# Self-attention scores on Trainium2: the four row groups of the array taken in turn, or one bank finished before the next

## The edit

The two outer loops of the score matmuls change places. Before, they went over the groups of heads outside and the row groups inside; now all eight matmuls of one row group, which fill one bank, come one behind the other, and then those of the next. The mask matmuls ahead of them stay as they were. `score_full[r]` is signalled after the last matmul of bank `r`, as before.

```diff
-            for g in range(GROUPS):
-                for r in range(ROWS):
-                    rows = slice(r * QH, (r + 1) * QH)
+            for r in range(ROWS):
+                rows = slice(r * QH, (r + 1) * QH)
+                for g in range(GROUPS):
                     for b in range(2):
                         at = p * P + b * SEQ
                         ins = pe.matmul(score[r][b * SEQ:(b + 1) * SEQ, g * P:(g + 1) * P],
                                         qT[rows, g, at:at + SEQ], kT[m % 2][rows, g, :, at:at + SEQ],
                                         start=False, stop=g == GROUPS - 1)
-                    if g == GROUPS - 1:
-                        ins.then_inc(score_full[r], 1)
+                ins.then_inc(score_full[r], 1)
```

## The computation

```python
q = (x @ Wq.T + bq).reshape(b, l, h, hd).transpose(0, 2, 1, 3)
k = (x @ Wk.T + bk).reshape(b, l, h, hd).transpose(0, 2, 1, 3)
v = (x @ Wv.T + bv).reshape(b, l, h, hd).transpose(0, 2, 1, 3)
scores = jnp.einsum('bhqd,bhkd->bhqk', q, k) / math.sqrt(hd)
scores = jnp.where(causal, scores, -jnp.inf)
att = jax.nn.softmax(scores, axis=-1)
out = jnp.einsum('bhqk,bhkd->bhqd', att, v)
```

## The kernel as it stood

| | before |
|---|---|
| time, median of 3 runs | 849.53 us (849.37 to 850.82) |
| the profiled execution's own time | 854.11 us |
| its span | 852.4 us |
| TensorE (PE) busy | 786.8 us, 92% |
| VectorE (DVE) busy | 511.4 us, 60% |
| ScalarE (ACT) busy | 424.9 us, 50% |
| GpSimd (POOL) busy | 317.6 us, 37% |
| mean granted TensorE clock | 0.972 |
| first and last start of the score matmuls | 35.3 and 294.9 us |

### Profiler output for the unedited kernel

One profiled execution on the slowest core, in us unless ns is written; L12 is line 12 of the kernel. 1 busy time (PEld: TensorE's weight loads), 2 busy tenths in 40 slices (PEclk: granted clock), 3 DMA queues, 4 the chain that ended last, 5 costly groups with the idle time before them and its releaser, 6 DMA issues. The chain is left out here.

```text
span 852.4 us, 32095 instructions
## 1 busy us (share of the span) xinstructions
PE 786.8 (92%) x13706; PEld 653.6 (77%) x13706; DVE 511.4 (60%) x1088; ACT 424.9 (50%) x841; POOL 317.6 (37%) x393
## 2 busy tenths in 40 slices
PE   4799999999999887999999999996999999999996
PEld 4788887888888565777777777773888998998894
DVE  5477777778886683666666666651563463453342
ACT  2645453554454345877777777863422321421320
POOL 2253233442333431522422422313443643552462
PEclk9899999999999898999999999999899999999999
DMA  7102102023101014123223223220501210220110
GB/s 273 48 2 76 52 26 74 3 77 111 52 27 38 27 55 160 63 80 105 62 84 101 62 81 104 87 87 17 198 29 47 74 51 23 74 74 0 50 50 25
DMA packets 31454, 58.07 MB, mean 68 GB/s; under 512 B 3872, under 2 KB 4128, under 8 KB 31392
## 3 DMA queue, kind: packets, MB, share of 16 engines
q1 hardware_dynamic: 31392, 57.18, 20.0%
HBM read 44.59 MB, written 12.58 MB: 67 GB/s over the span
## 5 line engine op out<-in xcount | busy, mean ns | idle before, releaser
L287 POOL TENSOR_TENSOR a_stage<-a_stage,a_rs 128x512 f32<-128x512 f32 x64 | 65.7, 1044 | 114.8 <-DVE a_rs L468 114.6
L997 DVE TENSOR_REDUCE b_mx<-bank 128x8 f32<-128x384 f32 x128 | 67.8, 550 | 34.7 <-PE bank L1127 34.7
L931 ACT ACTIVATE b_probT<-bank 128x512 f32<-128x512 f32 x128 | 66.9, 604 | 42.1 <-PE bank L1142 42.0
L1473 ACT ACTIVATE c_relu<-bank 128x256 f32<-128x256 f32 x64 | 24.3, 380 | 100.6 <-PE bank L119 100.6
L119 PE MATMUL bank<-c_xT_hi,e_up_hi 128*128 128x256 f32 x256 | 72.4, 283 | 1.5 <-DVE c_xT_lo L1528 1.5
L871 POOL TENSOR_TENSOR b_kmask<-b_k_flat,b_place_of 128x1024 f32<-128x1024 f32 x32 | 60.0, 1896 | 33.4 <-PE bank L1127 33.4
L119 PE MATMUL bank<-c_xT_lo,e_up_hi 128*128 128x256 f32 x256 | 72.2, 282 | 0.0
L119 PE MATMUL bank<-c_xT_hi,e_up_lo 128*128 128x256 f32 x256 | 72.1, 282 | 0.0
L1001 DVE TENSOR_TENSOR b_prob<-bank,b_mx 128x384 f32<-128x384 f32 x128 | 67.5, 548 | 0.0
L1142 PE MATMUL bank<-ident,b_prob 128*128 128x128 f32 x512 | 66.5, 286 | 0.1
L341 ACT ACTIVATE a_stage<-a_stage 128x512 f32<-128x512 f32 x64 | 40.1, 630 | 51.8 <-DVE a_stage L460 51.6
(11 more groups left out here) (201 smaller groups left out, 2162.8 us busy)
## 6 DMA issues: line engine op xcount, KB each, us to landing
a_xin<-in_x SPq DMA_DIRECT2D x8, 512.0 KB, 4.0
a_xres<-in_x SPq DMA_DIRECT2D x16, 256.0 KB, 3.4
after_attention<-a_yo SPq DMA_DIRECT2D x16, 256.0 KB, 2.1
b_xin<-after_attention SPq DMA_DIRECT2D x16, 256.0 KB, 2.7
b_xres<-after_attention SPq DMA_DIRECT2D x16, 256.0 KB, 3.3
b_cin<-in_ctx SPq DMA_DIRECT2D x16, 256.0 KB, 2.6
b_cin_v<-in_ctx SPq DMA_DIRECT2D x16, 256.0 KB, 2.8
after_window<-b_yo SPq DMA_DIRECT2D x16, 256.0 KB, 2.9
```

The lines of the kernel that those rows point to most:

```text
L287: pool.tensor_tensor(prob[:, r], prob[:, r], rs[:, r].unsqueeze(2).to_broadcast([P, GH, SEQ]), ALU.mult).then_inc(prob_ready, 1)
L931: act.activation(probT[:, r], work.tile(u)[:].rearrange("p (g t) -> p g t", t=P), ACT.Copy)\
L997: dve.tensor_reduce(mx[:, r, :], scores_of(r), AX_X, ALU.max).then_inc(mx_ready, 1)
```

## Expected

The prediction took TensorE to bound the self-attention: 849.5 us plus 34 us for 16 longer score calls, minus 3 us of softmax waits, gives about 881 us, range 860 to 899, with 0.87 for slower by over 0.2%.

## Timing with the edit

Run time went up by 2.0%.

The kernel after takes 866.5 us (median of four runs, 865.95 to 869.91) against 849.45 us before: ratio 1.0199, 95% interval 1.0171 to 1.0228. It is 17 us slower.

What follows compares the result with a forecast made beforehand.

Steps and rivals of the forecast that it cites:

- TensorE bounds the self-attention: Self-attention: TensorE is nine tenths or more busy, so a scores call's extra time goes almost fully to the end, 16 times.
- a call without overlap of row groups costs 2.8 us more: Scores call: 64 instructions on two tiles at 61 ns each take 3.9 us, 2.8 us more, 44 us for 16 calls.
- The 61 ns for an instruction: Scores call: line 1096's projection, two tiles, needs 31 ns at 64 moving columns; taken as double at 128 columns.
- Row groups overlap in part: Scores call: the next row group may start before the last is through; 2.1 us more per call, 34 us for 16.
- The forecast's other bound: Scores call: if two row groups overlap most of the time, it takes about 2 us, the kernel only 14 us longer.
- The lookahead that was left as an open quantity: TensorE in the scores call: how far ahead it looks, so whether instructions of later row groups run together with earlier ones.
- 3 us come back: Softmax waits: 3 us given back, as bank 0 comes a little earlier and more TensorE work hides the softmax.
- The weight loads' wait of 7.3 us: Self-attention before the change: TensorE's weight loads waited only 7.3 us in all for the softmax.
- The strongest way to the other side: Scores call: all four row groups still run together, call stays 1.14 us, waits shrink, 846 us; faster by over 0.2%: 0.06.
- the first bank full some 0.7 us earlier: Scores call, within the 846 us case: the first bank fills some 0.7 us earlier and takes away part of the 7.3 us waits.

## Looking back

### Why the prediction was right, and which terms were off

The main cause of the 17 us: a call of the self-attention scores takes 2.52 us of TensorE instead of 1.14 us, and there are 16 of them on the engine that sets the end. In the old order eight small tiles of the array (four row groups by two halves of the columns) work at once. In the new one 16 instructions in a row go to two tiles, each takes one per 109 ns, and the next row group gets to start only 0.50 us after the last. Orders of the same 64 instructions that differ in nothing else show it: eight tiles in turn 1.14 us; four tiles in turn 1.55 us, whether they lie in two row groups or in four (ratios to the kernel before 1.002 and 1.0024); the change with two tiles 2.52 us (1.0199); one tile at a time 4.47 us (1.0953). Four and six instructions in a row to a tile set the limit: 1.45 and 2.94 us (1.003 and 1.0327).

Step by step:

- *TensorE bounds the self-attention, so what a call loses goes nearly whole to the end.* Right. The calls lost 22.1 us, the kernel 17.
- *The engine will have only two tiles at work instead of eight, and a call without overlap of row groups costs 2.8 us more.* The 61 ns for an instruction, taken by doubling that of a two-tile projection with half the columns, were 109 / 2 = 55 ns in the first half microsecond of the call.
- *Row groups overlap in part, so 2.1 us more for a call, 34 us in all.* This was the mis-sized term. The overlap is larger: a row group starts when its predecessor has three starts left on each tile, and the call got 1.38 us longer, 22 us in all. The forecast's other bound, "about 2 us" for a call, was too low; it was taken from the scores of the windowed attention, which overlap their row groups well, but these give each of four tiles only two instructions before the next row group, and here it is eight to each of two. The lookahead that was left as an open quantity had a simple form that a run could show: with six instructions in a row to each tile a call took 2.94 us, with four in a row 1.45 us.
- *3 us come back, because the softmax gets the first bank a little earlier and has more TensorE work to hide behind.* About 5 us came back, 2.3 us of it there, and only by the second of the two reasons. The first bank is full 1.11 us into a call, before the change 1.12 us; the softmax starts at the same moment of a call that lasts 1.38 us longer. In the profiled executions the waits of the transposes of the probabilities went from 6.4 to 5.2 us, and a wait of 1.1 us for the last bank of the scores went away, 7.5 us to 5.2 us together; with VectorE held until all four banks were full, so that the softmax started 1.6 us later, they were 7.4 us again. The kernel's time was too scattered in that run to show it (ratio 1.0205, 1.0136 to 1.0274). The weight loads' wait of 7.3 us, on which the forecast rested, stayed at 7.1 us. The rest of what came back lies in interruptions within the score calls (5.2 to 1.7 us), of which a low clock in the last call took 1.3 us back (it cost 0.8 us before and 2.1 us after), and in time in the windowed attention in which TensorE waited for nothing that the profile shows (6.0 to 4.9 us). The interruptions differ between executions of one kernel, and their cause was not tested.
- *The strongest way to the other side: the engine looks ahead over all four row groups.* It does not get so far. With eight instructions in a row for each of two tiles, no start of the second row group came before 0.50 us. Nor was the first bank full some 0.7 us earlier, as that way assumed, but 0.01 us.

The forecast of 881 us was 14.5 us too high; 12 us of that are the size of the call, and 2 us what came back.

Two statements of the Trainium skill would have led to another picture: TensorE: Matmul & The Clock Gate, The mechanism, says that weight loads overlap with running matmuls only when the row group differs, and that matmuls start strictly in program order. Here the measurement decides against both as a description of small tiles: with row groups in the same sequence, one tile at a time took 4.47 us a call and two tiles of one row group 2.52 us, while four tiles took 1.55 us in two row groups as in four; and if starts kept program order, four instructions in a row to one tile, 109 ns apart, could not give 32 of them in the first half microsecond.

### What to carry to other kernels

When small matmuls are packed into tiles of the array, write the loops so that the tile changes fastest: the loop that stays on a tile belongs outside the loops over row groups and column halves. A few instructions in a row to one tile are covered: with two in a row, as before the change, a call took 1.14 us, with four 1.45 us. With six or eight in a row the tile holds up everything behind it, and the kernel pays for most of it when TensorE is the bound. Putting the matmuls of one bank together need not fill that bank earlier: here its 16 instructions share two tiles in either order, and it was full after 1.11 us instead of 1.12 us while the other three came 0.4 to 1.3 us later. Look at which tiles a bank's work goes to before you reorder for it.

### What the runs showed of the hardware

- Starts on one tile of 32 rows by 64 columns come 109 ns apart for 128 moving f32 columns (the first two of a call 160 ns). Starts on different tiles can come 7 ns apart; with eight tiles at work they came 17 ns apart from about 0.5 us into the call on.
- Where more than four instructions in a row go to a tile, the next tile starts when the tile ahead has three of them left to start: of eight, after 0.49 us with one tile ahead, 0.50 us with two, 0.51 us with four; of six, after 0.28 us.
- An order that leaves most of the array idle can cost more than its own time: with one tile at a time the granted clock in the self-attention from 108 to 300 us was 0.88 instead of 0.97, and about 28 of the 81 us lost lay outside the 53 us that the calls lose at full clock.
